# Bias rows kept on one partition and added, with the residual, by TensorE

## The chip, the cores and the metric

The kernel runs on one Trainium2 chip, the same program on all 8 cores. Each core computes one sample of the batch, and no core sends anything to another. The metric is the device time of the slowest core, in microseconds (us).

## The reference

The input x has shape (8, 128, 128): 8 samples, 128 tokens, 128 channels. Four layers follow one another. For one sample, with `ln` a LayerNorm without weights and `c` a condition vector of 128 channels:

```python
# layers 0 to 2: self attention, cross attention over 77 context tokens, MLP
x = x + g_sa * (self_attention(ln(x) * (1 + scale) + shift) @ w_so + b_so)
x = x + g_ca * (cross_attention(..., context)              @ w_co + b_co)
x = x + g_ff * (act(... @ w_m1 + b_m1)                     @ w_m2 + b_m2)
# gates, scales and shifts are rows of  silu(c) @ w_ada + b_ada  (layer 2: without silu)
# layer 0: no gate on the cross attention; layer 1: windows of 64 tokens, the 16 best keys
# of 77, a gated MLP; layer 2: rotary keys and a mask, no bias on w_so and w_co
# layer 3: attention over 77 prototypes, a router over 3 experts, a gated output
x = x + sigmoid(h_gate @ gate_w2 + gate_b2) * (sum_e p_e * expert_e(...) @ out_w + out_b)
```

Attention has 16 heads of 8 channels. All sums are float32.

## The kernel before

Everything of a sample fits on chip: X is one tile of 128 tokens (partitions) by 128 channels. The program is a list of eleven phases, `PHASES`: self, cross and GELU MLP (0 to 2), window, top-16 and gated MLP (3 to 5), rotary self, cross and GELU MLP (6 to 8), prototypes (9) and experts (10). For each engine a loop over the phases writes the engine's instructions in a fixed order, and semaphores join the engines; nothing is reordered, so an instruction that waits holds up all that stands behind it on its engine.

A phase 0 to 9 begins with a LayerNorm. `statistics` (VectorE) waits for `x_updated`, takes the statistics of X and adds epsilon; `norm` (GpSimd) raises to the power -0.5; `normalise` (VectorE, L1154) makes XN; `transpose_xn` (TensorE, L859) transposes it; `modulate` (VectorE, L1172 or L1162) makes HT. Then come the phase's own products. A head phase ends in `project_out`: a transpose of ON, a copy by ScalarE, and the product with the output weights (L1003) into the bank BY. An MLP phase ends in four products that add up in BY (L1017). Then `residual` (VectorE, L1390) adds that bank to X, or to XP where the projection has a bias. XP is X plus the bias row, made on GpSimd early in the phase by `with_bias`.

Between the end of one phase and the transpose of the next, TensorE does work that does not depend on X (`setup`: context keys, values, shifts and scales of later phases) and then a number of 128x512 products of zeros, `idle(n)` (L738), which keep its clock up. The numbers are fixed by hand in `IDLE`; for the LayerNorm of phases 1 to 8 they are 4, 4, 4, 5, 2, 1, 1, 1. A float32 product is two passes on TensorE, a transpose one. "A pair" below is the two passes of one product.

The bias rows of the output projections, of the gates and of the last layer (17 rows of 128) lie in one tensor in HBM. One DMA copies them to every partition (`ROWS_BC`, 1088 KB), a second one does the same with the router's three biases (`router_b`). Both are queued on SyncE's queue behind the largest part of layer 0's weights and ahead of the weights of layers 1 to 3. In phase 0 VectorE waits for both in `read_rows` (L1233), between two copies that the attention's end needs. The gates are made on TensorE by `setup_rows` (L850, with the condition broadcast over 128 columns) and the biases are added when VectorE reads the bank. In phase 0 `setup_rows` stands between the transposes of head group 1 and those of head group 2; in phases 3 and 6 it stands between `transpose_xn` and the projections of q, k and v. The value bias reaches the output through the output weights: its product (L853, L767) has 128 equal rows.

ScalarE has activation tables, and `preload` runs a one-element activation that makes it load the next one: in the attention before an MLP after the last copy, and after an MLP's last activation.

## Time and profile before

| | us |
|---|---|
| device time, median of 3 runs | 132.83 |
| lowest and highest of the runs | 132.32, 134.9 |
| span of the profiled execution, slowest core | 132.1 |
| spans of its 8 cores | 125.1 to 132.1 |
| TensorE busy (slowest core) | 111.6 |
| VectorE busy | 78.9 |
| ScalarE busy | 61.7 |
| GpSimd busy | 24.2 |

The profile is one execution apart from the three runs. It gives its time as the span from the first to the last instruction of a core; no time of its own around that is listed, and the median of the runs lies 0.7 us above the slowest core's span, the lowest run 0.2 us. Eight cores run the same program on data of the same shapes, so cores of one execution can be compared instruction by instruction: what one core has and another has not is due to when data arrived or to the clock. TensorE's busy time includes the products of zeros, so its share of 85% says little.

### The profile page before, as it was taken

The page shows a single profiled execution, that of the slowest core. Times are in us where ns is not written, and L with a number is a line of the kernel's source. Part 1 is how long each engine was busy: PE and PEld are TensorE (multiplying, and loading weights), DVE is VectorE, ACT ScalarE, POOL GpSimd, SP SyncE. Part 2 cuts the span into 40 slices and gives each one's busy share as a digit, 9 for nine tenths or more (in the row PEclk, how much of TensorE's full clock was granted, in tenths as well). Part 3 has the DMA queues.
Part 4 walks back from the last instruction along what each step waited for, and adds up shares of the span by engine and source line. Part 5 has one row for each costly group of instructions (what it writes and reads, how often), then busy time and mean ns, then how long its engine had stood idle before and what let it go on. Part 6 is the DMA issues. An engine that isn't in the chain of part 4 may idle for free.

```text
span 132.1 us, 2189 instructions; the slowest of 8 cores (125.1 to 132.1 us)
## 1 busy us (share of the span) xinstructions
PE 111.6 (85%) x738; PEld 69.0 (52%) x738; DVE 78.9 (60%) x322; ACT 61.7 (47%) x184; POOL 24.2 (18%) x46
## 2 busy tenths in 40 slices
PE   7799709999988997899966989967998998897991
PEld 2366405656654473565213556653465654585970
DVE  6568334245836378546999546747874684464362
ACT  4569500045862849303609451820970095471740
POOL 5100017110002209020082004018500100201000
PEclk9999975556999999999999999999999999999998
DMA  4698399999000000000000000000000000000000
GB/s 90 127 250 293 90 344 304 350 348 385 37 0 0 5 0 0 0 0 5 0 2 0 0 0 0 5 0 0 0 0 0 7 0 2 2 0 0 5 0 20
DMA packets 2032, 8.83 MB, mean 67 GB/s; under 512 B 612, under 2 KB 1380, under 8 KB 1380
## 3 DMA queue, kind: packets, MB, share of 16 engines
q1 hardware_dynamic: 1876, 8.62, 20.6%
q8 instruction: 6, 0.10, 0.3%
q10 hardware_dynamic: 144, 0.07, 0.2%
q14 instruction: 6, 0.05, 0.1%
HBM read 8.61 MB, written 0.07 MB: 66 GB/s over the span
## 4 chain that ended last, share of the span: by engine, by line
PE 27%; issue 20%; DVE 10%; ACT 6%; POOL 5%; POOLq 1%; DVEq 0%; ACTq 0%
PE PS L1025 2%; PE PS L738 2%; DVE left_a L1311 2%; PE PS L1017 2%; PE PS L1009 2%; PE PS L1058 1%; DVE top8a L1305 1%; ACT E L638 1%; ACT E L624 1%; ACT PT L645 1%; PE PS L859 1%; DVE left_b L1324 1%; POOL rstd L474 1%; POOL QZ L537 1%; ACT QZ L585 1%
## 5 line engine op out<-in xcount | busy, mean ns | idle before, releaser
L738 PE MATMUL PS<-zero_b 128*128 128x512 bf16 x70 | 24.4, 435 | 2.4 <-POOL zero_b L464 0.9
L624 ACT ACTIVATE E<-PS,MX 128x128 f32<-128x128 f32 (+2 forms) x48 | 12.0, 366 | 10.4 <-DVE MX L1292 10.3
L474 POOL TENSOR_TENSOR rstd<-var_eps,minus_half 128x1 f32<-128x1 f32 x10 | 5.5, 551 | 60.7 <-DVE var_eps L1149 60.7
L1292 DVE TENSOR_REDUCE MX<-PS 128x4 f32<-128x512 f32 (+2 forms) x20 | 11.0, 551 | 6.5 <-PE PS L938 6.1
L738 PEld LDWEIGHTS PS<-zero_b 128*128 128x128 bf16 x70 | 7.7, 126 | 10.7 <-issue 3.7
L585 ACT ACTIVATE QZ<-PS,FIRST 32x128 f32<-32x128 f32 x15 | 5.4, 359 | 15.1 <-PE PS L869 10.7
L956 PE MATMUL PS<-FIRST,E 128*77 128x128 f32 (+1 forms) x66 | 10.3, 282 | 2.3 <-ACT E L624 1.5
L956 PEld LDWEIGHTS PS<-FIRST,E 128*77 128x77 f32 (+1 forms) x66 | 7.4, 144 | 7.0 <-ACT E L624 4.1
L572 ACT ACT_TABLE_LOAD x8 | 10.3, 1283 | 0.1
L993 PE MATMUL PS<-FIRST,OT 128*128 128x128 f32 x24 | 5.1, 319 | 3.9 <-DVE OT L1348 3.9
L938 PE MATMUL PS<-KM,QZ 128*128 128x512 f32 (+1 forms) x18 | 7.4, 555 | 1.2 <-DVE KM L1219 0.9
L1154 DVE TENSOR_SCALAR XN<-X,mean_var,rstd 128x128 f32<-128x128 f32 x10 | 3.8, 383 | 6.7 <-POOL rstd L474 6.7
L1390 DVE TENSOR_TENSOR X<-XP,PS 128x128 f32<-128x128 f32 x7 | 2.0, 287 | 9.3 <-PE PS L1003 6.2
L660 ACT ACTIVATE ONT<-PS 128x128 f32<-128x128 f32 (+2 forms) x7 | 1.7, 262 | 12.0 <-PE PS L997 12.0
L645 ACT ACTIVATE PT<-PS 77x512 f32<-77x512 f32 (+2 forms) x10 | 5.9, 594 | 1.6 <-PE PS L956 1.6
L993 PEld LDWEIGHTS PS<-FIRST,OT 128*128 128x128 f32 x24 | 2.9, 149 | 5.8 <-DVE OT L1348 4.1
L938 PE MATMUL PS<-KMC,QZ 128*128 128x308 f32 x14 | 5.8, 572 | 0.0
L859 PE MATMUL PS<-FIRST,XN 128*128 128x128 f32 x10 | 3.3, 332 | 2.6 <-DVE XN L1154 2.5
L938 PEld LDWEIGHTS PS<-KM,QZ 128*128 128x128 f32 x18 | 3.3, 189 | 4.3 <-issue 2.2
L1344 DVE COPY PT<-PS 128x512 f32<-128x512 f32 (+2 forms) x8 | 4.9, 618 | 1.0 <-PE PS L956 0.9
L638 ACT ACTIVATE E<-PS,MX 128x77 f32<-128x77 f32 x16 | 3.9, 326 | 2.8 <-DVE left_a L1311 2.7
L1172 DVE TENSOR_SCALAR HT<-PS,PRM 128x128 f32<-128x128 f32 (+2 forms) x9 | 3.5, 394 | 2.9 <-PE PS L859 2.9
(231 smaller groups left out, 234.4 us busy)
## 6 DMA issues: line engine op xcount, KB each, us to landing
W<-in_w SPq DMA_DIRECT2D x1, 2052.5 KB, 27.6
W<-in_w SPq DMA_DIRECT2D x1, 1920.0 KB, 18.8
W<-in_w SPq DMA_DIRECT2D x1, 1600.0 KB, 21.9
W<-in_w SPq DMA_DIRECT2D x1, 1088.0 KB, 8.3
ROWS_BC<-in_rows SPq DMA_DIRECT2D x1, 1088.0 KB, 12.2
W<-in_w SPq DMA_DIRECT2D x1, 192.0 KB, 4.2
W<-in_w SPq DMA_DIRECT2D x1, 128.0 KB, 3.3
TABLES<-in_tables SPq DMA_DIRECT2D x1, 128.0 KB, 18.3
```

What stands on the lines that cost most here:

```text
L474: pool.tensor_tensor(rstd[:, :], var_eps[:, :], minus_half[:, :], ALU.pow).then_inc(rstd_done.sem, 1)
L572: act.activation(table_probe[:, 3 + p:4 + p], table_probe[:, 0:1], func)
L585: ins = act.activation(QZ[lo:hi, c, :], PS[lo:hi, BQ, 0:P], ACT.Identity, bias=vcol(l, "q" if kind in CTX else "qkv", 0, 1, lo, hi))
L624: ins = act.activation(dst[:, j, :], bank(c, j * n, j * n + n), ACT.Exp, bias=MX[:, c, j:j + 1])
L638: ins = act.activation(E1[:, c, j, :], bank(c, j * NC, j * NC + NC), ACT.Exp, bias=MX[:, c, j:j + 1])
L645: act.activation(dst, src, ACT.Copy).then_inc(pt_ready[c].sem, 1)
L738: pe.matmul(bank(at, 0, 512), zero_b[:, :].broadcast_to([P, P]), zero_b[:, :].broadcast_to([P, 512]), start=True, stop=True)
L938: ins = pe.matmul(bank(c, h0 * n, h1 * n), QZ[:, c, :], keys_of(p)[:, h0:h1, 0:n], start=kind not in (CROSS, ROPE), stop=True)
L956: ins = pe.transpose(bank(BT[c], j * P, j * P + P, n), E[:, c, j, 0:n], ident)
L993: pe.transpose(bank(c, P, 2 * P), OT[:, c, :], ident).then_inc(ot_done.sem, 1)
L1292: dve.tensor_reduce(MX[:, c, :], bank(c, 0, CH * n).rearrange("p (h k) -> p h k", h=CH), AX.X, ALU.max, negate=True).then_inc(max_done.sem, 1)
L1344: dve.tensor_copy(dst, src).then_inc(pt_ready[c].sem, 1)
```

## The change

All bias rows, the router's too, become one row on partition 0 (`ROWS1`, 8.7 KB), loaded by one DMA that is queued ahead of the masks and of the large weights. Both broadcast DMAs are gone. TensorE adds a bias with a product of a 1x128 tile of ones and the row: for the gates in `setup_rows`, for the output projections in `add_bias`, for the router and for the last gate (`gate2`). `carry_x` puts X into the bank BY by a product with the identity, the output projection adds to it, and `residual` is gone: the bank is the new x. `statistics` reads that bank, and ScalarE copies it to X (`save_x`) for `normalise`, which waits for it. `with_bias` and XP are gone from GpSimd. The table loads for and after an MLP move behind `save_x`. Two products of zeros at the end of a head phase are gone: `carry_x` and, where there is a bias, `add_bias` stand in their place. The value bias's products have one row instead of 128.

```diff
 SyncE:
             sp.dma_start(W[0][:, W0_QKV:W0_FIRST], w_dram[0][:, W0_QKV:W0_FIRST]).then_inc(loaded["w0_qkv"], 16)
+            sp.dma_start(ROWS1[:, :], rows).then_inc(loaded["rows"], 16)
             sp.dma_start(key_mask_u[:, 0, :], key_mask0).then_inc(loaded["masks"], 16)
...
             sp.dma_start(W[0][:, W0_FIRST:], w_dram[0][:, W0_FIRST:]).then_inc(loaded["w0"], 16)
-            sp.dma_start(ROWS_BC[:, :, :].rearrange("p r d -> p (r d)"), rows.partition_broadcast(P)).then_inc(
-                loaded["rows"], 16)
             sp.dma_start(CT[:, :], ctx_t).then_inc(loaded["context"], 16)
-            sp.dma_start(router_b[:, :], router_row.partition_broadcast(P)).then_inc(loaded["rows"], 16)
 ScalarE:
+            def save_x(p):
+                act.wait_ge(stats_done.sem, stats_done.count(p))
+                act.activation(X[:, :], bank(BY, 0, P), ACT.Copy).then_inc(x_saved.sem, 1)
...
+                if kind in NORMED and p > 0:
+                    save_x(p)
                 if p in QK_AT:
                     copy_qk(p)
+                if p > 0 and PHASES[p - 1] in MLPS:
+                    preload(ACT.Exp, p)
+                if kind in MLPS:
+                    preload({GELU: ACT.Gelu, GELUT: ACT.Gelu_apprx_tanh, GLU: ACT.Silu}[kind], p)
 TensorE, setup_rows:
-                ins = pe.matmul(bank(BSET, 0, n), condition(l).broadcast_to([P, P]), w(l, "gates", 0, n), start=True,
-                                stop=True)
+                pe.matmul(bank(BSET, 0, n), condition(l).broadcast_to([P, P]), w(l, "gates", 0, n), start=True,
+                          stop=False)
+                ins = pe.matmul(bank(BSET, 0, n), ones_f[:, :], row(ROW[l, "g_ff" if l == 0 else "gates"], NGATES[l]),
+                                start=False, stop=True)
                 if l < 2:
-                    ins = pe.matmul(bank(BSET, 384, 512), vcol(l, "qkv", 2).broadcast_to([P, P]), w(l, "so"),
-                                    start=True, stop=True)
+                    ins = pe.matmul(bank(BSET, 384, 512, 1), vcol(l, "qkv", 2), w(l, "so"), start=True, stop=True)
 TensorE:
+            def carry_x(p):
+                if p == 0:
+                    pe.wait_ge(loaded["x"], 16)
+                else:
+                    pe.wait_ge(x_saved.sem, x_saved.count(p))
+                pe.matmul(bank(BY, 0, P), ident, X[:, :], start=True, stop=False)
+
+            def add_bias(p):
+                wait_setup(pe, bias_folded, p)
+                wait_setup(pe, co_read, p)
+                pe.matmul(bank(BY, 0, P), ones_f[:, :], row(out_bias(p)), start=False, stop=False)
+
             def project_out(p):
+                carry_x(p)
                 pe.wait_ge(on_ready.sem, on_ready.count(p, 2))
                 pe.transpose(bank(BON, 0, P), ON[:, :], ident).then_inc(onT_done.sem, 1)
-                idle(1, BX)
+                if out_bias(p) is None:
+                    idle(1, BX)
+                else:
+                    add_bias(p)
...
             def mlp(p):
                 kind, l = PHASES[p], LAYER[p]
+                carry_x(p)
+                add_bias(p)
                 pe.wait_ge(h_ready.sem, h_ready.count(p))
...
+                pe.matmul(bank(BX, 0, P), ones_f[:, :], row(ROW[3, "gate2"]), start=True, stop=False)
                 pe.wait_ge(hidden_ready, 1)
-                pe.matmul(bank(BX, 0, P), HE[:, 0, :], w(3, "gate2"), start=True, stop=True).then_inc(gate2_done, 1)
+                pe.matmul(bank(BX, 0, P), HE[:, 0, :], w(3, "gate2"), start=False, stop=True).then_inc(gate2_done, 1)
...
-                    idle(1, BX)
                     project_out(p)
 VectorE:
-                    dve.wait_ge(x_updated.sem, x_updated.count(p - 1))
-                dve.bn_stats(stats[:, :], X[:, :]).then_inc(stats_done.sem, 1)
+                    dve.wait_ge(y_done.sem, y_done.count(p - 1))
+                    dve.bn_stats(stats[:, :], bank(BY, 0, P)).then_inc(stats_done.sem, 1)
...
             def normalise(p):
+                if p > 0:
+                    dve.wait_ge(x_saved.sem, x_saved.count(p))
...
-            def residual(p):
-                dve.wait_ge(xp_ready.sem, xp_ready.count(p))
-                dve.wait_ge(y_done.sem, y_done.count(p))
-                base = X if out_bias(p) is None else XP
-                dve.tensor_tensor(X[:, :], base[:, :], bank(BY, 0, P), ALU.add).then_inc(x_updated.sem, 1)
```

In `read_rows` the sum with the bias rows becomes a copy of the same size. In the router the first sum is gone (the bias is in the bank), and ScalarE's last tanh reads the bank of `gate2` without a sum ahead of it. The numbers in `IDLE` stay as they were.

## Rows read from the trace of the kernel before

**Rows 1.** The cores: span, and mean granted TensorE clock.

```profile
core 0: 125.1 us, clock 1.000
core 1: 132.1 us, clock 0.944
...
core 6: 126.2 us, clock 0.996
```

**Rows 2.** Timeline of core 1: start, duration, instruction, idle time before and its releaser.

```profile
12.23 0.60 PE L850 MATMUL PS<-W,silu_cond 128*128 128x256 f32 x2
...
18.70 0.42 DVE L1233 TENSOR_TENSOR GATES<-PS,ROWS_BC 128x256 f32<-128x256 f32 x1 [4.29 <-DMA router_b<-in_router_row]
...
40.51 0.35 DVE L1154 TENSOR_SCALAR XN<-X,mean_var,rstd 128x128 f32<-128x128 f32 x1 [0.66 <-POOL rstd L474]
```

**Rows 3.** Core 1, DMA issues: layer 0's large weights, size, us to landing.

```profile
W<-in_w SPq DMA_DIRECT2D x1, 1088.0 KB, 8.3
```

**Rows 4.** Core 1, busy time by stretch (windows): last columns clock, DMA share, GB/s.

```profile
18.70:32.00 13.30, 12.31 (x37) 7.29 (x38) 5.72 (x21) 3.01 (x11) 3.79 (x6) 0.50 0.99 346
```

**Rows 5.** Timeline of core 6, phase 0.

```profile
14.72 0.60 PE L850 MATMUL PS<-W,silu_cond 128*128 128x256 f32 x2
```

**Rows 6.** Timeline of core 0, phase 0, around the gates' product.

```profile
13.63 0.60 PE L850 MATMUL PS<-W,silu_cond 128*128 128x256 f32 x2
...
14.40 0.72 ACT L628 ACTIVATE E<-D 128x512 f32<-128x512 f32 x1
...
15.17 0.66 PE L963 MATMUL PS<-FIRST,E 128*128 128x128 f32 x4
...
15.73 0.41 DVE L1233 TENSOR_TENSOR GATES<-PS,ROWS_BC 128x256 f32<-128x256 f32 x1
```

**Rows 7.** Timeline of core 0, from the end of phase 1 to phase 2's transpose.

```profile
31.91 0.29 DVE L1390 TENSOR_TENSOR X<-XP,PS 128x128 f32<-128x128 f32 x1 [1.41 <-PE PS L1003]
...
32.24 0.29 DVE L1145 BATCH_NORM_STATS2 stats<-X 128x6 f32<-128x128 f32 x1
...
32.78 1.03 PE L738 MATMUL PS<-zero_b 128*128 128x512 bf16 x4
...
33.60 0.34 DVE L1154 TENSOR_SCALAR XN<-X,mean_var,rstd 128x128 f32<-128x128 f32 x1 [0.66 <-POOL rstd L474]
34.00 0.33 PE L859 MATMUL PS<-FIRST,XN 128*128 128x128 f32 x1 [0.18 <-DVE XN L1154]
```

**Rows 8.** Timeline of core 0, start of the MLP of phase 2.

```profile
34.16 0.38 PE L738 MATMUL PS<-zero_b 128*128 128x512 bf16 x1
34.37 0.41 DVE L1172 TENSOR_SCALAR HT<-PS,PRM 128x128 f32<-128x128 f32 x1 [0.42 <-PE PS L859]
...
34.83 1.16 PE L1009 MATMUL PS<-HT,W 128*128 128x128 f32 x8 [0.29 <-DVE HT L1172]
```

**Rows 9.** Timeline of core 0, from zeros to projections of phase 3.

```profile
38.29 1.04 PE L738 MATMUL PS<-zero_b 128*128 128x512 bf16 x4
...
39.23 0.33 PE L859 MATMUL PS<-FIRST,XN 128*128 128x128 f32 x1
...
39.40 0.81 PE L850 MATMUL PS<-W,silu_cond 128*128 128x384 f32 x2
39.60 0.60 DVE L1172 TENSOR_SCALAR HT<-PS,PRM 128x96 f32<-128x96 f32 x2 [0.42 <-PE PS L859]
...
40.27 0.48 PE L871 MATMUL PS<-HT,W 128*128 128x128 f32 x2
```

**Rows 10.** Timeline of core 0, phase 4: ones times a row of 308.

```profile
52.69 0.78 PE L905 MATMUL PS<-key_terms,ones_f 1*128 1x308 f32 x2
...
53.40 0.49 PE L869 MATMUL PS<-HT,W 128*128 128x128 f32 x2
```

**Rows 11.** Timeline of core 1, experts: ones times a row of 128.

```profile
125.90 0.48 PE L1055 MATMUL PS<-BEO,ones_f 1*128 1x128 f32 x2
...
126.32 0.71 PE L1058 MATMUL PS<-E2O,HE 128*128 128x128 f32 x4
```

More of the change, by code:

```diff
@@ L233, in build @@
         HT = sb("HT", [P, P])
-        XP = sb("XP", [P, P])
         QZ = sb("QZ", [P, NCH, P])
@@ L383, in build @@
         y_done = event("y_done", HEADS + MLPS)
-        x_updated = event("x_updated", HEADS + MLPS)
+        x_saved = event("x_saved", [kind for kind in NORMED if kind != SELF])
         ps_done = sem("ps_done")
@@ L1210, in add_bias_row @@
             def add_bias_row(l, name):
-                row = ROWS_BC[:, ROW[l, name], :]
-                return dve.tensor_tensor(row, bank(BSET, 384, 512), row, ALU.add)
+                bias = row(ROW[l, name])
+                return dve.tensor_tensor(bias, bank(BSET, 384, 512, 1), bias, ALU.add)
             def mask_heads(dst, keys, bias, n, h0=0, h1=CH):
@@ L1229, in read_rows @@
                 wait_setup(dve, rows_done, p)
-                if l == 0:
-                    dve.wait_ge(loaded["rows"], 32)
-                n, at = NGATES[l], ROW[l, "g_ff" if l == 0 else "gates"]
-                ins = dve.tensor_tensor(GATES[:, l, 0:n, :], bank(BSET, 0, n * P).rearrange("p (j d) -> p j d", d=P),
-                                        ROWS_BC[:, at:at + n, :], ALU.add)
+                n = NGATES[l]
+                ins = dve.tensor_copy(GATES[:, l, 0:n, :], bank(BSET, 0, n * P).rearrange("p (j d) -> p j d", d=P))
                 if l < 2:
@@ L1515, in _ @@
                     glu(p)
-                if kind in HEADS + MLPS:
-                    residual(p)
                 if kind == PROTO:
@@ L1604 @@
     out = nc.dram_tensor("out", (P, P), mybir.dt.float32, kind="ExternalOutput").ap()
-    build(nc, aps["first"], aps["x"], aps["ctx"], aps["tables"], aps["rows"], aps["router_row"], aps["key_mask0"],
-          aps["key_mask2"], aps["self_mask"], [aps[f"w{l}"] for l in range(4)], out)
+    build(nc, aps["first"], aps["x"], aps["ctx"], aps["tables"], aps["rows"], aps["key_mask0"], aps["key_mask2"],
+          aps["self_mask"], [aps[f"w{l}"] for l in range(4)], out)
     maps = [{"in_" + name: arr for name, arr in {**shared, **one}.items()} for one in own]
```

85 lines of the change are left out of this document (32 added, 53 removed).

## The prediction

> **What bounds the kernel now.** I read the cores first. The same program takes 125.1 us on core 0 and 132.1 us on core 1, whose mean granted clock is 0.944 where core 0 has 1.000 [rows 1]. The metric is the slowest core, so the question is what core 1 has that core 0 has not. The timeline answers it. Core 1 reaches the gates' product at 12.23 us, earlier than core 0 at 13.63; but VectorE then stands still for 4.29 us in phase 0, until the bias rows and the router's row are there, and reads the gates at 18.70 where core 0 reads them at 15.73, with no wait [rows 2, 6]. The releaser named there is the router's row, the last of what stands in the queue behind the 1088 KB of weights, which took 8.3 us to land themselves [rows 3]. A stretch-by-stretch view then shows the second part of the bill. TensorE had nothing to do in that wait, and its granted clock is 0.50 all the way from 18.70 to 32 us [rows 4]: 1.2 GHz instead of 2.4. So core 1, 1.40 us ahead at the gates' product, is 2.97 us late at the gates' read and 6.91 us late at the XN of phase 2 (40.51 against 33.60) [rows 2, 7]. The wait cost 4.37 us and the clock 3.94 us, and the rest of the program runs level: 6.91 us is the difference of the spans but for 0.1. The same view of the other cores has a wait of 1.5 to 4.4 us in cores 2, 3, 5 and 7; none of it in 0, 4 and 6.
>
> A core without that wait runs 111.5 us from the gates' product to its end: 125.1 less 13.63 on core 0, 126.2 less 14.72 on core 6 [rows 1, 5, 6]. So I count with two sums: what the change does to these 111.5 us, and which core comes latest to the gates' product. Past that point the chain of waits goes through all engines in turn. At the phase boundaries VectorE and GpSimd hold it, elsewhere mostly TensorE and ScalarE.
>
> **The wait for the rows.** It goes, on all cores. The row is 8.7 KB and is queued ahead of the 1088 KB of weights, and TensorE's own product waits for those weights anyway. No gap of TensorE remains that was as long as core 1's, so the clock has no cause to fall. The new DMA issue is about 0.4 us on SyncE and delays masks and weights by that. The weights landed 8.3 us after an issue at 3.3, so at 11.6; 12.0 is still before 12.23. The masks are converted by VectorE ahead of the first keys; I take 0.1 us, with 0 and 0.4 as ends. Core 1 would then end about 2.5 us before core 6. **Core 6 is the slowest core after the change**: it loses no wait, since it had none. Most of what the slow cores gain is therefore not seen in the metric; 132.1 can fall to 126.2 at most by this part, 5.9 us.
>
> **What the boundaries gain.** On every core the residual goes: from its start to that of the statistics is 0.33 us [rows 7]. The statistics then read the bank. A two-scalar operation of VectorE takes 0.41 from the bank (HT) and 0.34 from X (XN) [rows 7, 8], a copy shows no difference; I take 0.29 us gained, between 0.26 and 0.33. `save_x` is off the path: it starts with the end of the statistics and needs some 0.3 us of ScalarE, while XN follows the statistics by 1.07 us (32.53 to 33.60) [rows 7]. The table loads that move behind it (1.5 us) end ahead of their use in every phase; the closest is phase 3, with 0.4 us to spare.
>
> The Trainium skill speaks against this step: its page VectorE: DVE Perf Modes, section on the TRN2 errata, gives a fixed term of 58 cycles from SBUF and 120 from PSUM. By that, an estimate, each of nine statistics costs 65 ns more, and the sum below would be 0.2 us higher.
>
> But a boundary gains only where TensorE is free for the transpose sooner. The zeros are fixed in number; four of them take 1.03 us and a single one 0.38 [rows 7, 8], so each holds TensorE for (1.03 - 0.38) / 3 = 0.22 us and the rest is its last result on its way. At phase 2 the four start at 32.78, TensorE is free at 33.64, the transpose begins at 34.00: 0.36 us of room, all of the gain comes through [rows 7]. At phase 3 it is 38.29 plus 0.86, which is 39.15, against 39.23: room for 0.07 [rows 9]. The same reading at the other seven gives 0.50 (phase 1), 0 (phase 4, where TensorE itself is last), 0.18 (phase 5), over 1 (phase 6), 0.25 (phase 7), 0.51 (phase 8), 0.58 (phase 9, of which the router's bias takes some 0.25). In phase 8 XN also took 0.12 us longer because GpSimd made XP beside it. Sum: four times 0.29, and 0.07, 0, 0.18, 0.25, 0.41: **2.07 us**.
>
> **What the bias rows cost.** The price of ones times a row comes from two places: 308 columns hold TensorE for 0.71 us (52.69 to 53.40) [rows 10], 128 columns for 0.42 (125.90 to 126.32) [rows 11]. A line through both gives 0.83 us for 384 and 0.63 for 256 columns. The lower end is the price of a full product with as many columns: a pair of 384 and one of 128 together hold TensorE from 39.40 to 40.27, 0.87 us, so 0.65 for the 384, 0.43 for 256 and 0.22 for the 128 [rows 9]. I take the line, since these are the same kind of instruction.
>
> - Phase 3: HT is ready at 40.20, and TensorE starts the key projection at 40.27, straight behind its gate products [rows 9]. Nothing hides 0.83 us more. Phase 6 is alike without the row of 128: 0.83. Behind both stand the projections, and for these all other engines.
> - Phase 0: 0.63 us more between the two sets of transposes. The last set started at 15.17, freed by the exponential that ended at 15.12; TensorE would otherwise have come to it 0.02 to 0.1 earlier [rows 6]. I take 0.61.
> - The MLPs: from the single block of zeros (34.16, free at 34.38) to the first product at 34.83 TensorE has 0.45 us [rows 8]. X takes 0.22 and the row 0.42, so 0.19 are left over; three times, 0.57.
> - `project_out`: X stands where a block of zeros of the same length stood, and the row (0.42) has the 0.6 us in which ScalarE copies ON. Nothing.
> - `gate2`: TensorE runs without a gap through the experts to the end, so 0.42 us. The router's shorter chain on VectorE hides behind that.
>
> Sum: 0.83 + 0.83 + 0.61 + 0.57 + 0.42 = **3.26 us**. With full-product prices it is 0.65 + 0.65 + 0.43 + 0 + 0.22 = 1.95.
>
> **The sum.** Core 6: 126.2 - 2.07 + 3.26 + 0.1 = 127.5 us of span. The median of the runs stands 0.7 over the profiled span; I add that: **128.2 us**, 3.5% faster than 132.83. With the cheap ends it is 126.2 - 2.3 + 1.95 + 0.7 = 126.6. About 2% is what a measurement of this kernel can tell from no change: 130.2.
>
> **The rivals.** *Rows nearly free* (0.2): TensorE runs the one-row products as fast as full ones and part of them in gaps. For it: the bf16 mask rows of one partition show no extra. Against it: rows 10 and 11. 125.5 to 127.2 us, 126.6 its centre.
>
> *The clock falls on some core all the same* (0.17): blocks of zeros are replaced by one-row passes, and eight cores must all stay up. The price is that of core 1, 3.9 us [rows 2, 4, 7]. On a core that starts early it ends at 12.23 + 111.5 + 1.3 + 3.9 + 0.7 = 129.6, on core 6 at 132.1. Half and half.
>
> *The wait moves to the weights* (0.03): if what held up the rows was the queue itself and now falls on the 1088 KB, TensorE waits at the gates' product instead, by some 2 to 3 us, on the cores that are early. They end near 14.7 + 111.5 + 1.3 + 0.7 = 128.2, like core 6; so the forecast would stand and its reason not.
>
> *Slower than before* (0.05): the same fall of the clock twice on the latest core, once because one-row passes replace zeros around the layer 0 outputs, once in the long search of phase 4, in which TensorE lives on zeros and the new order comes in at another moment. Core 6 then takes 127.5 + 7.8 + 0.7 = 136.0. It decides from the second fall on: with one, the core is still at 132.1, level with before. Core 0 has one-row passes at both places of rows 10 and 11 without a fall, which speaks against it.
>
> A page speaks to the first rival. The Trainium skill, TensorE: Matmul & The Clock Gate, section Why this matters for your kernels, says that a product with a short contraction takes the same time as a full one. By it the sum would be the cheap one, 126.6; the rows show 0.2 us more a pair.
>
> **How the numbers follow.** The forecast has 0.55, rows nearly free 0.2, one fall 0.17, moved wait 0.03, slower 0.05. Faster by over 2%: 0.55 + 0.2 + 0.03 and half of 0.17 less a remainder for cores that start later than core 6: 0.83. Slower by over 2%: 0.04. Within: 0.13. The range runs from 125.4, the cheap sum on a slowest core that starts like core 0 (1.1 earlier), to 130.8, past the fall on an early core.
>
> **What would show it.** Right: no wait for a DMA at the gates' read, granted clock 1.00 on all cores after the start, the key projection of phases 3 and 6 some 0.8 us later behind the transpose, boundaries 0 to 0.3 us shorter and the transpose of phases 3 and 4 unmoved, 0.42 us more ahead of the last gate. Wrong: a core whose clock falls between 14 and 34 us; a wait of TensorE for weights at the gates' product; ones times a row at 0.22 us; XN waiting for ScalarE; a start of the slowest core much unlike 14.72 at the gates' product, since that time is not set by the change.

## The result, and the profile after

The changed kernel takes 135.02 us (median of 21 runs, 132.87 to 137.59), the kernel before 132.83 us in 21 runs beside it. The ratio is 1.010, 95% interval 1.006 to 1.015: 1% slower, which is within the 2% of no change. The forecast was 128.2 us, with a range of 125.4 to 130.8. All ratios here leave out runs that the chip's state disturbed, so they can differ from the ratio of two medians (1.016 here).

The cores after, as in [rows 1]:

```profile
core 0: 129.8 us, clock 0.965
core 1: 128.1 us, clock 0.970
...
core 4: 131.4 us, clock 0.968
```

Core 1 lost its 4.4 us wait and the low clock behind it [rows 2, 4]: 132.1 became 128.1. But core 0, which had had no wait, went from 125.1 to 129.8. Every core has become slower by itself, and five of them (0, 1, 3, 4, 5) lose another 1.2 to 2.6 us to the clock.

To see where, I laid the phases side by side: from the start of XN in one phase to that in the next, on a core whose clock did not fall. The first column runs from the gates' product of phase 0 to the XN of phase 1, the last from the XN of phase 9 to the end. The same phase mostly agrees within 0.03 us between such cores; in phases 0 and 1 a few are 0.1 to 0.2 longer. All kernels of this study are in it; their edits come below.

| us | 0 | 1 | 2 | 3 | 4 | 5 | 6 | 7 | 8 | end | sum |
|---|---|---|---|---|---|---|---|---|---|---|---|
| before | 7.38 | 12.60 | 5.23 | 12.77 | 21.40 | 6.54 | 16.36 | 11.75 | 5.36 | 12.10 | 111.5 |
| after | 7.93 | 12.34 | 6.39 | 13.70 | 21.40 | 6.58 | 16.96 | 11.49 | 5.20 | 12.96 | 115.0 |
| e2 bias row later | 7.92 | 12.34 | 5.53 | 13.69 | 21.40 | 6.47 | 16.95 | 11.48 | 5.38 | 12.96 | 114.1 |
| e3 zeros back | 8.05 | 12.45 | 6.27 | 13.75 | 21.52 | 6.44 | 16.95 | 11.48 | 5.19 | 12.96 | 115.1 |
| e4 before, rows early | 7.38 | 12.60 | 5.24 | 12.77 | 21.40 | 6.54 | 16.36 | 11.74 | 5.36 | 12.12 | 111.5 |
| e5 full rows | 7.73 | 12.34 | 5.15 | 13.50 | 21.40 | 6.30 | 16.56 | 11.49 | 4.99 | 12.30 | 111.8 |
| e6 bank as x | 7.40 | 12.28 | 5.04 | 12.66 | 21.40 | 6.30 | 16.04 | 11.48 | 5.03 | 12.13 | 109.8 |
| e7 fewer zeros | 7.39 | 12.29 | 5.04 | 12.46 | 20.96 | 6.15 | 16.05 | 11.48 | 5.04 | 12.14 | 109.0 |
| e8 full rows, early | 7.73 | 12.34 | 6.20 | 13.50 | 21.40 | 6.30 | 16.56 | 11.48 | 4.92 | 12.34 | 112.8 |
| e9 gates one row | 7.92 | 12.33 | 5.15 | 13.69 | 21.40 | 6.30 | 16.96 | 11.49 | 4.99 | 12.33 | 112.6 |
| e10 bank, all full | 7.39 | 12.29 | 5.03 | 12.46 | 20.83 | 6.15 | 16.05 | 11.48 | 5.04 | 10.93 | 107.7 |
| e11, e12: 32, 64 rows | 7.40 | 12.29 | 5.03 | 12.47 | 20.97 | 6.15 | 16.05 | 11.49 | 5.04 | 12.10 | 109.0 |

The change adds 3.5 us to every core, where the forecast had 1.3. Four places in the trace after show it.

Phase 2, timeline of core 0, beside [rows 8]:

```profile
34.80 0.41 DVE L1188 TENSOR_SCALAR HT<-PS,PRM 128x128 f32<-128x128 f32 x1 [0.60 <-PE PS L852]
...
35.13 0.53 DVE L1236 SCALAR_TENSOR_TENSOR KMC<-PS,FIRST 128x308 f32<-128x308 f32 x1
35.57 0.28 DVE L1221 COPY VC<-PS 77x128 f32<-77x128 f32 x1
35.77 0.27 DVE L1228 TENSOR_TENSOR ROWS<-PS,ROWS 1x128 f32<-1x128 f32 x1
...
36.19 0.45 PE L1000 MATMUL PS<-ROWS,ones_f 1*128 1x128 f32 x2 [0.99 <-DVE ROWS L1228]
36.57 1.16 PE L1022 MATMUL PS<-HT,W 128*128 128x128 f32 x8
```

HT is ready at 35.2, and the fc1 products could begin. They begin at 36.57, because `add_bias` is queued ahead of them on TensorE and waits for a bias row. VectorE makes that row (L1228) only after HT, KMC and VC. In the kernel before, GpSimd waited for it, and nobody waited for GpSimd yet.

Phases 0 and 3, timelines of core 0, beside [rows 6] and [rows 9]:

```profile
14.13 0.69 PE L844 MATMUL PS<-ROWS,ones_f 1*128 1x256 f32 x2
...
14.76 0.38 PE L847 MATMUL PS<-W,FIRST 128*1 128x128 f32 x2
15.06 0.66 PE L949 MATMUL PS<-FIRST,E 128*128 128x128 f32 x4
```

```profile
41.02 0.81 PE L842 MATMUL PS<-W,silu_cond 128*128 128x384 f32 x2
41.76 0.91 PE L844 MATMUL PS<-ROWS,ones_f 1*128 1x384 f32 x2
42.59 0.38 PE L847 MATMUL PS<-W,FIRST 128*1 128x128 f32 x2
```

Read the distance from one start to the next, not the durations, which overlap. The one-row pairs hold TensorE for 0.63 (256 columns) and 0.83 us (384), as forecast. But L842, a product that was there before, now takes 0.74 to the next start; a pair of that length took 0.65 [rows 9]. The product ahead of a one-row product pays 0.09 us too.

The same lines show a price that the forecast had not counted. The value bias's product (L847) now gives one row where it gave 128, and takes 0.30 us to the next start; it is 0.31 in e5 below, where the product ahead is a full one. In the kernel before it took 0.23, core 0:

```profile
14.06 0.39 PE L853 MATMUL PS<-W,FIRST 128*128 128x128 f32 x2
14.29 0.60 PE L956 MATMUL PS<-FIRST,E 128*128 128x128 f32 x4
```

End, timeline of core 2, beside [rows 11]; first the statistics and XN (VectorE), then TensorE at the router and at the last gate:

```profile
114.01 0.30 DVE L1159 BATCH_NORM_STATS2 stats<-PS 128x6 f32<-128x128 f32 x1 [1.39 <-PE PS L1030]
...
115.45 0.35 DVE L1170 TENSOR_SCALAR XN<-X,mean_var,rstd 128x128 f32<-128x128 f32 x1 [0.74 <-POOL rstd L473]
```

```profile
115.53 0.38 PE L820 MATMUL PS<-ROWS,ones_f 1*128 1x3 f32 x2
115.84 0.49 PE L1038 MATMUL PS<-FIRST,W 128*128 128x128 f32 x2
116.17 0.27 PE L852 MATMUL PS<-FIRST,XN 128*128 128x128 f32 x1
...
121.88 0.49 PE L1067 MATMUL PS<-W,HE 128*128 128x128 f32 x2
122.30 0.48 PE L1069 MATMUL PS<-BEO,ones_f 1*128 1x128 f32 x2
```

The statistics take 0.30 us from the bank and took 0.29 from X [rows 7]. XN starts 1.44 us behind them, where it was 1.36: GpSimd's wait is 0.74 in place of 0.66. XN is ready at 115.8, yet its transpose begins at 116.17: TensorE is still busy with the router's bias and the pair behind it. At the last gate the pair of W and HE (L1067) takes 0.42 to the next start, twice the 0.22 of such a pair between full ones.

Last the clock. Windows of core 4, phase 4; columns: busy time of TensorE, its weight loads, VectorE, ScalarE and GpSimd, then granted clock, DMA share, GB/s:

```profile
52.00:54.00 2.00, 1.89 (x16) 1.31 (x14) 0.63 (x3) 0.41 (x3) 0.45 (x1) 1.00 0.00 0
54.00:56.00 2.00, 2.00 (x10) 1.05 (x10) 0.62 (x3) 0.00 (x0) 0.10 (x1) 0.65 0.00 0
56.00:58.00 2.00, 2.00 (x5) 0.68 (x4) 0.86 (x2) 0.00 (x0) 0.00 (x0) 0.50 0.00 0
```

The clock goes from 1.00 to 0.50 (2.4 to 1.2 GHz) between 54 and 56 us, though TensorE was busy there: 1.89 and 2.00 of 2.00 us. It had been less busy a little earlier, 1.73 from 50 to 52 and 1.07 from 46 to 48; but core 0, whose clock held there, shows 1.62 and 1.08 in the same two stretches. Phase 4 takes 24.0 us on cores 3, 4 and 5, and 21.4 on the others. A core that is busy on paper can fall all the same; behind the wait for the rows [rows 4] it had been idle.

### The profile page after: what moved, and what is told of

The parts are those of the page before. It is cut to its first block, busy times and chain, and to the rows that moved or that the text cites. A ratio compares the mean times of both kernels' runs of the same rounds, so it can differ in the third digit from the quotient of the medians.

```text
span 131.4 us, 2238 instructions; the slowest of 8 cores (128.1 to 131.4 us)
## 1 busy us (share of the span) xinstructions
PE 117.1 (89%) x770; PEld 74.4 (57%) x770; DVE 76.0 (58%) x311; ACT 64.1 (49%) x193; POOL 21.2 (16%) x39
## 4 chain that ended last, share of the span: by engine, by line
PE 67%; DVE 16%; ACT 11%; issue 3%; POOL 1%; DVEq 0%; ACTq 0%; POOLq 0%
PE PS L729 8%; ACT E L612 7%; PE PS L931 6%; PE PS L949 4%; PE PS L980 4%; PE PS L1038 4%; PE PS L747 3%; PE PS L1030 3%; PE PS L1022 2%; PE PS L1000 2%; PE PS L1014 2%; DVE left_a L1323 2%; PE PS L986 2%; PE PS L844 2%; PE PS L956 2%
## 5 line engine op out<-in xcount | busy, mean ns | idle before, releaser
L729 PE MATMUL PS<-zero_b 128*128 128x512 bf16 x60 | 19.5, 435 | 2.3 <-POOL zero_b L463 0.9
L729 PEld LDWEIGHTS PS<-zero_b 128*128 128x128 bf16 x60 | 6.0, 117 | 10.0 <-issue 3.5
L1159 DVE BATCH_NORM_STATS2 stats<-PS 128x6 f32<-128x128 f32 x9 | 2.7, 299 | 12.6 <-PE PS L1014 8.1
L931 PE MATMUL PS<-KM,QZ 128*128 128x512 f32 (+1 forms) x18 | 8.3, 617 | 0.9 <-DVE KM L1235 0.9
L560 ACT ACTIVATE X<-PS 128x128 f32<-128x128 f32 x9 | 2.5, 278 | 9.0 <-DVE stats L1159 9.0
L931 PEld LDWEIGHTS PS<-KM,QZ 128*128 128x128 f32 x18 | 3.9, 230 | 4.5 <-issue 2.4
L980 PE MATMUL PS<-PT,VC 77*32 77x128 f32 x96 | 4.7, 282 | 0.6 <-ACT PT L633 0.6
L638 ACT ACTIVATE PT<-PS 77x256 f32<-77x256 f32 (+2 forms) x12 | 3.7, 360 | 2.8 <-PE PS L956 2.5
L931 PE MATMUL PS<-KMC,QZ 128*128 128x308 f32 x14 | 5.1, 511 | 0.0
```

The source lines that it names most:

```text
L729: pe.matmul(bank(at, 0, 512), zero_b[:, :].broadcast_to([P, P]), zero_b[:, :].broadcast_to([P, 512]), start=True, stop=True)
L931: ins = pe.matmul(bank(c, h0 * n, h1 * n), QZ[:, c, :], keys_of(p)[:, h0:h1, 0:n], start=kind not in (CROSS, ROPE), stop=True)
L980: ins = pe.matmul(PS[32 * j:32 * j + 32, c, 0:P], vals[0:n, CH * c + j, :], PT[0:n, c, j, :], start=True, stop=True, skip_group_check=True)
```

## The experiments

**e1: the kernel before again.** This gives the noise of the method and more cores to read.

> The kernel before, once more, for the spans and clocks of its eight cores in many executions. Theory A (the slowest core is one that waited for the bias rows and then ran at the low clock): in each execution the slowest core has 129 to 132 us and a mean clock of 0.94 to 0.97, and some cores have 125 to 126 us at 0.99 or more. Theory B (the profiled execution was unlucky, most executions are limited by something else): slowest cores with a clock above 0.98, or all eight within 2 us.

Measured: 132.06 us, ratio 0.994 (0.989 to 0.999). In its twelve executions the slowest core took 128.8 to 133.8 us at a mean clock of 0.916 to 0.970, much as Theory A has it but with lower ends. An interval that misses 1 by so little with the same program says how far to trust half a per cent. The gates' product begins between 11.7 and 16.1 us over all profiles here, and which core is late changes from execution to execution. The 111.5 us behind it were there again.

A late start is a matter of TensorE's pace. Here are two projections ahead of the gates' product in the kernel before, on core 6, the late one of the forecast, and then on core 1:

```profile
7.04 0.63 PE L876 MATMUL PS<-HT,W 128*128 128x128 f32 x2
7.47 0.63 PE L889 MATMUL PS<-W,HT 128*128 128x128 f32 x2
```

```profile
6.78 0.39 PE L876 MATMUL PS<-HT,W 128*128 128x128 f32 x2
7.00 0.39 PE L889 MATMUL PS<-W,HT 128*128 128x128 f32 x2
```

The pair takes 0.43 us to the next start on core 6 and 0.22 on core 1, and the ten score products behind them are busy for 5.89 and 3.71 us. That looks like the low clock, but the granted clock reads 1.00 on both there, so it isn't shown.

**e2: the MLP's bias product behind fc1.**

```diff
 mlp(p):
     carry_x(p)
-    add_bias(p)
     pe.wait_ge(h_ready.sem, ...)
     for j in range(HID): ... fc1 ...
+    add_bias(p)
```

> The changed kernel with the bias row of an MLP added behind its four first products instead of ahead of them. Theory A (TensorE waits there for VectorE to have read layer 1's bias product, 0.99 us in phase 2, and the products behind it wait too): phase 2 from XN to XN falls from 6.39 to 5.3 us, phases 5 and 8 stay within 0.1, each core is 1.1 us shorter and the median time 1 us lower than that of the changed kernel. Theory B (phase 2 is longer by the price of the two products themselves): 6.2 us or more, and no change of the time.

Measured: phase 2 fell from 6.39 to 5.53 us, so the wait was worth 0.86; phase 8 rose by 0.17, since there the bias had stood in a gap. The sum of a core fell from 115.0 to 114.1. The time did not: 135.18 us, ratio 1.012 (1.002 to 1.022). The clock fell on seven of eight cores, on six of them at the end. Windows of core 4 (TensorE busy, clock, DMA share, GB/s):

```profile
118.00:120.00 2.00, 2.00 (x16) 1.00 0.00 0
120.00:122.00 2.00, 2.00 (x10) 0.65 0.00 0
```

TensorE is again full when the clock goes. Phase 2 once more, where the bias product (L1000) now stands between full ones:

```profile
35.53 1.16 PE L1021 MATMUL PS<-HT,W 128*128 128x128 f32 x8
36.62 0.48 PE L1000 MATMUL PS<-ROWS,ones_f 1*128 1x128 f32 x2
37.03 0.71 PE L1030 MATMUL PS<-WG0m,G 128*128 128x128 f32 x4
```

**e3: the products of zeros back.** If the padding that the change took away kept the clock up, it should help.

```diff
 project_out(p):
+    idle(1, BX)
     carry_x(p)
     ...
-    if out_bias(p) is None:
-        idle(1, BX)
-    else:
+    idle(1, BX)
+    if out_bias(p) is not None:
         add_bias(p)
```

> The changed kernel with the two products of zeros at the end of every head phase put back beside the new products. Theory A (the clock falls at the start of phase 4 because these zeros are gone): the fall near 54 us, in three of eight cores of the changed kernel, is seen in at most one; phase 4 takes 21.4 us everywhere and the median is 2 us lower. Theory B (the fall comes from elsewhere): it stays at a rate of two to four cores in eight, with phase 4 at 23.9 us there, and the time is within 0.5 us of the changed kernel's.

Measured: 133.54 us, ratio 1.009 (1.006 to 1.013). Phase 4 took 21.52 us on all eight cores, with no fall in it, but two cores fell at the end and one in phase 6, and the zeros cost 0.1 us in phases 0, 1 and 4. The ratio is that of the changed kernel, though the median is 1.5 us lower. In the executions that the ratios count, the mean clock is under 0.95 on 2 of 72 cores here and on 9 of 72 of the changed kernel, so the zeros may have spared some falls; whether they mattered for phase 4 is left open by one profile. They are not what made the kernel slower.

**e4: the kernel before with its rows split.** Only the wait for the rows is taken away. The five rows of layer 0 (320 KB) go ahead of the 1088 KB of weights, the other twelve behind layer 1's weights.

```diff
+    sp.dma_start(ROWS_BC[:, 0:5, :]..., rows[0:5 * P].partition_broadcast(P)).then_inc(loaded["rows0"], 16)
     sp.dma_start(W[0][:, W0_FIRST:], ...)
-    sp.dma_start(ROWS_BC[:, :, :]..., rows.partition_broadcast(P)).then_inc(loaded["rows"], 16)
     sp.dma_start(W[1][:, :], ...)
+    sp.dma_start(ROWS_BC[:, 5:, :]..., rows[5 * P:].partition_broadcast(P)).then_inc(loaded["rows"], 16)
```

> The kernel before, with the five bias rows that layer 0 needs in a broadcast DMA of their own (320 KB) ahead of layer 0's large weights, the other twelve and the router's row behind layer 1's weights. Theory A (the wait and the clock that falls behind it are what sets the slowest core): no wait for rows in phase 0 on any core, spans 125 to 127.5 us, median 4 to 5 us under the kernel before, ratio 0.96 to 0.97. Theory B (the clock falls on some core of eight in any case, at one place or another): the wait is gone, but the slowest core still has a mean clock of 0.97 or less and the median falls by 0 to 2 us.

Measured: 130.0 us, ratio 0.980 (0.972 to 0.988). No core waits for rows, and the phases are those of before. So the wait was worth 2.7 us of the median. The forecast had up to 5.9, from one execution in which the cores without a wait reached 126.2 at most. Here the spans are 124.9 to 128.1: cores that begin late take the place of the cores that waited, and two fell (phase 6 of core 2, phase 4 of core 6). The 320 KB may also have given some of the gain back, since they now go ahead of the weights. The gates' product begins at 13.4 to 15.1 us in place of 12.2 to 14.7, and core 2 waits for those weights:

```profile
15.05 0.70 PE L852 MATMUL PS<-W,silu_cond 128*128 128x256 f32 x2 [1.18 <-DMA W<-in_w]
```

**e5: the same products over 128 rows.** This is e2, but the bias rows stand on partition 0 of a table whose other 127 partitions are zero, and the ones on partition 0 of a 128x128 tile. GpSimd zeroes the table first, so the rows' DMA moves from SyncE's queue to ScalarE's, behind that.

```diff
-        ROWS1 = sb("ROWS1", [1, NROW * P + NE])
+        ROWS1 = sb("ROWS1", [P, NROW * P + NE])
+        ones_first = sb("ones_first", [P, P])
 add_bias(p), and so for the gates, the router and gate2:
-    pe.matmul(bank(BY, 0, P), ones_f[:, :], row(out_bias(p)), start=False, stop=False)
+    pe.matmul(bank(BY, 0, P), ones_first[:, :], rows_all(out_bias(p)), start=False, stop=False)
```

> The changed kernel with the MLPs' bias product behind the fc1 products, and every one-row bias product made a product over 128 rows: the bias rows stand on partition 0 of a table of 128 partitions whose others are zero, and the ones stand on partition 0 of a 128x128 tile. Theory A (a contraction over one row is itself dear, and a stretch of such products leaves TensorE's clock to fall): the pair of 384 columns of the self phases falls from 0.83 us towards the 0.65 us of a full pair of that length, the gates' 256-column pair from 0.62 to about 0.45, the fall at the end of the kernel goes on most cores, and the median falls to about 132.5. Rival B (the price is that of float32 columns, however many rows they contract, and the clock falls for something else): the pairs keep their 0.62 to 0.83 us, falls come as often as in the kernel with the bias product moved behind fc1 alone, and the median stays at 134.5 to 136.

Measured: 129.64 us, ratio 0.988 (0.980 to 0.997), against 1.012 for e2. A product with 128 times as much to contract is the cheaper one: the ratios are 0.024 apart, or 3.2 us of the whole, and the medians 5.5. Phase 2 shows how:

```profile
36.11 1.16 PE L1031 MATMUL PS<-HT,W 128*128 128x128 f32 x8
37.11 0.39 PE L1010 MATMUL PS<-ROWS,ones_first 128*128 128x128 f32 x2
37.33 0.83 PE L1040 MATMUL PS<-WG0m,G 128*128 128x128 f32 x6
```

The fc1 products take 1.00 us to the bias pair's start in place of 1.09, the pair 0.22 in place of 0.41; phase 2 as a whole is 0.38 shorter, so some 0.1 is left for what stands behind. Over the program this is 114.1 less 111.8, 2.3 us on each core. Between the start and the kernel's last microseconds no core's clock fell, with the same columns in the same order; by the ratios 0.9 us is left for those falls. They are rarer, not gone: this profile is of the fastest of six executions, and in each of the other five some core has a mean clock of 0.957 or 0.958, where no core of this profile is under 0.979. The time lies 2.1 us above the slowest core's span in e5, e8 and e9, and 1.8 in the other kernels; why is open. The window of core 0 where core 4 of e2 fell:

```profile
120.00:122.00 2.00, 2.00 (x14) 1.00 0.00 0
```

**e6: the other half of the change, alone.** e4, and of the change the bank as x: the identity product, LayerNorm on the bank, `save_x`, the moved table loads. GpSimd still adds the bias from rows on all partitions, so the identity product carries XP where there is a bias. In an MLP `carry_x` stands behind fc1 and replaces no zeros.

```diff
 project_out(p), mlp(p):
-    idle(1, BX)
+    carry_x(p)
-    pe.matmul(bank(BY, 0, P), ONT[:, :], wo, start=True, stop=True)
+    pe.matmul(bank(BY, 0, P), ONT[:, :], wo, start=False, stop=True)
 statistics(p):
-    dve.bn_stats(stats[:, :], X[:, :])
+    dve.bn_stats(stats[:, :], bank(BY, 0, P))
```

> The kernel before, with its rows' transfer split as in the run before this one, and of the change only its second half: TensorE carries x into the bank of each output projection by an identity product that stands in the place of two products of zeros, LayerNorm reads that bank, ScalarE writes X, and VectorE's residual add is gone. The bias is still added by GpSimd from rows on all partitions. Theory A (the boundaries gain what the missing residual add took, about 0.28 us, where no product of zeros holds TensorE longer): phases 1, 2, 6, 7 and the end shorter by 0.2 to 0.3 us each, phases 3, 4, 5 and 8 by 0 to 0.25, about 1.5 to 2 us per core in all, so 128 to 128.7 us where the split alone gave 130.0. Rival B (TensorE's identity product and the fixed zeros take the room, and the clock falls oftener with less padding): phases change by less than 0.1 us each or phase 4 and the end gain 1.3 to 2.6 us on some core, and the median is 130 to 131.

Measured: 126.86 us, ratio 0.968 (0.958 to 0.978). The sum of a core falls by 1.7 us, from 111.5 to 109.8: phases 1, 2, 5, 6, 7 and 8 by 0.2 to 0.3 each, phase 3 by 0.1, phases 0 and 4 and the end by nothing. One core's clock fell at the end. The median is below the 128 to 128.7 expected; by the ratios 1.6 us separate it from e4, as the phases say. Phase 0 shows no gain because here the identity product waits for GpSimd, core 2:

```profile
17.70 0.49 PE L1012 MATMUL PS<-XP,FIRST 128*128 128x128 f32 x2 [0.55 <-POOL XP L515]
```

The changed kernel carries X there and has no such wait.

**e7: fewer zeros ahead of the transpose in phases 3, 4 and 5.**

```diff
-"norm": {1: 4, 2: 4, 3: 4, 4: 5, 5: 2, ...}
+"norm": {1: 4, 2: 4, 3: 3, 4: 3, 5: 1, ...}
```

> The kernel of the run before this one, with fewer products of zeros ahead of the LayerNorm's transpose in phases 3, 4 and 5 (3, 3 and 1 in place of 4, 5 and 2). Theory A (these products stand in the way once VectorE is earlier): phases 3, 4 and 5 are each shorter by 0.1 to 0.25 us and the clock holds; 0.3 to 0.6 us per core. Rival B (they keep TensorE's clock up through the phase behind them): phase 4 shows 24 us in place of 21.4 on more cores than in the run before this one, and the median is 1 to 2.5 us longer.

Measured: 126.4 us, ratio 0.965 (0.956 to 0.975). The three phases are 0.20, 0.44 and 0.15 us shorter. No clock fell in this profile. Between e6 and e7 the whole time shows no certain difference, the phases do.

**e8: full rows, but the bias product ahead of fc1.** With after, e2 and e5 this completes a square: place against rows.

```diff
 mlp(p), from e5:
     carry_x(p)
+    add_bias(p)
     ... fc1 ...
-    add_bias(p)
```

> The changed kernel with the bias products over 128 rows (zeros on 127 partitions, as in the run with full rows), but the MLPs' bias product where the change put it, ahead of the fc1 products. It parts the two costs. Theory A (the one-row contraction brings the clock falls and the dearer pairs, the place of the MLP's bias product only its wait): phase 2 is 6.2 us again, phase 5 about 6.4 and phase 8 about 4.8, the time from the gates' product to the end is 112.5 us against 111.8 with the bias product behind, no core falls in phase 4 or at the end, and the median is 130.2 to 130.8. Rival B (the wait of 1 us in phase 2 leaves TensorE idle and the clock falls behind it): falls in phase 4 on one to three cores as in the changed kernel, and the median is 132 to 134.

Measured: phase 2 is 6.20, the sum of a core 112.8, 1.0 over e5, and no clock fell in the profile, the wait of 1 us notwithstanding. The median is 131.8 us, between what the two theories expected; the ratio is 0.991 (0.986 to 0.996), 0.3% over that of e5, which the intervals don't separate. The profile is again of the fastest execution. In eight of the twelve the slowest core has a mean clock of 0.970 or 0.971, under the 0.986 that is the least here, so the clock does fall on some core in most of them; where, no trace shows. So the square reads: place 0.9 to 1.0 us a core either way, rows 2.2 to 2.3 us a core either way, and falls much more often with one row.

**e9: the gates over one row again.** From e5, only the three gates' bias products (256, 384, 384 columns) go back.

```diff
-    ins = pe.matmul(bank(BSET, 0, n), ones_first[:, :], rows_all(...), ...
+    ins = pe.matmul(bank(BSET, 0, n), ones_f[:, :], row(...), ...
```

> The kernel with full rows and the bias product behind fc1, but the gates' bias products of phases 0, 3 and 6 (256, 384 and 384 columns) over one row again. Theory A (every one-row product costs its own 0.1 to 0.2 us, and what stands just behind a run of them falls): phase 0, 3 and 6 are each longer by 0.15 to 0.25 us than with full rows, the other phases as there, a fall in phase 4 or 6 shows on no to two cores, none at the end; median 130.3 to 131.5. Rival B (the gates' products alone bring all the falls): the median is 133 or more, with the end low on some cores too. Rival C (the falls come from the one-row products at the end and in the MLPs alone): 129.7 to 130.3 and no fall.

Measured: 130.88 us, ratio 0.993 (0.987 to 0.999). Phases 0 and 3 are 0.19 longer each, phase 6, where full products stand on both sides, 0.40. The clock fell on five cores, three in phase 4, one in phase 6 and one in phase 0; none at the end, where the products are full. Core 1 in phase 4:

```profile
62.00:64.00 2.00, 1.27 (x7) 1.00 0.00 0
64.00:66.00 2.00, 1.19 (x4) 0.84 0.00 0
```

That fall is of the other kind, in the search of phase 4 with TensorE partly idle, over 20 us behind the gates' products. It was there in one core of before and of e4 too. That the gates' rows made falls more frequent is borne out by the other executions: in those that the ratios count, the mean clock is under 0.975 on 22 of 64 cores, and on 6 of 80 of e5 and e8.

The fall in phase 0, on core 5, comes behind a wait of TensorE, not behind one-row products alone; phase 0 takes 9.40 us there and 7.92 elsewhere. From 16 to 18 us its granted clock is 0.50. The gates' product:

```profile
13.64 0.70 PE L852 MATMUL PS<-W,silu_cond 128*128 128x256 f32 x2 [1.23 <-DMA ROWS<-in_rows]
```

The changed kernel's profile has no such wait, which points at e5's new queue for the rows. e8 waits too, 0.88 us on its core 3, without a fall. In the whole time the intervals don't separate e9 from e5.

**e10: the one-row products that were there before, made full.** From e7, the experts' bias rows (three pairs of 128 columns) and the key terms of phase 4 (one pair of 308).

```diff
-    pe.matmul(bank(e, 0, P), ones_f[:, :], BEO[0:1, e, :], start=True, stop=False)
+    pe.matmul(bank(e, 0, P), ones_first[:, :], BEO[:, e, :], start=True, stop=False)
-    pe.matmul(bank(0, 0, CH * n), ones_f[:, :], key_terms[:, :, :], start=True, stop=False)
+    pe.matmul(bank(0, 0, CH * n), ones_first[:, :], key_terms[:, :, :], start=True, stop=False)
```

> The fastest version so far (the bank as x, fewer zeros) with the one-row products that the kernel before has too made products over 128 rows: the experts' bias rows at the end and the key terms of phase 4 (308 columns). Theory A (the price is in the contraction over one row): the end is shorter by 0.1 to 0.3 us, phase 4 by 0.1, and falls behind them are rarer; median 125.8 to 126.3 against 126.4. Rival B (only products fed from the new table are dear): end and phase 4 as they were, within 0.05 us.

Measured: 124.92 us, ratio 0.950 (0.939 to 0.961), the fastest of all. The end is 1.2 us shorter, not 0.1 to 0.3. The expectation counted the pairs and not their neighbours. e7 and then e10, TensorE on core 0:

```profile
117.21 0.39 PE L1074 MATMUL PS<-W,HE 128*128 128x128 f32 x2
117.53 0.48 PE L1076 MATMUL PS<-BEO,ones_f 1*128 1x128 f32 x2
117.94 0.71 PE L1079 MATMUL PS<-E2O,HE 128*128 128x128 f32 x4
118.58 0.48 PE L1076 MATMUL PS<-BEO,ones_f 1*128 1x128 f32 x2
```

```profile
117.31 0.39 PE L1082 MATMUL PS<-W,HE 128*128 128x128 f32 x2
117.53 0.39 PE L1084 MATMUL PS<-BEO,ones_first 128*128 128x128 f32 x2
117.76 0.61 PE L1087 MATMUL PS<-E2O,HE 128*128 128x128 f32 x4
118.21 0.39 PE L1084 MATMUL PS<-BEO,ones_first 128*128 128x128 f32 x2
```

From start to start: the pair ahead 0.32 against 0.22, the bias pair 0.41 against 0.23, the four products between two bias pairs 0.64 against 0.45. So a one-row pair between full products costs about 0.1 us ahead, 0.19 itself and 0.1 behind, 0.39 in all; three of them make the 1.2. Phase 4 fell from 20.96 to 20.83. Two cores had a low clock at or in phase 4 (22.05 and 22.89 us).

**e11 and e12: 32 and 64 rows.** e10 with these contractions cut to fewer partitions.

```diff
-    pe.matmul(bank(e, 0, P), ones_first[:, :], BEO[:, e, :], start=True, stop=False)
+    pe.matmul(bank(e, 0, P), ones_first[0:32, :], BEO[0:32, e, :], start=True, stop=False)
```

> The kernel of the run before this one (experts' bias rows and key terms over 128 rows), with the two contractions cut to 32 rows. Theory A (what costs is that the product spans few partitions, and the passes behind it pay for the change back): an expert's four products behind its bias pair begin 1.06 us apart as with one row, not 0.67 us, and the end is 12.1 us, not 10.9; median 125.8 to 126.4. Rival B (only a single row is dear): end 10.9 us and median 124.9.

> The same with 64 rows. Theory A (the price comes with any product that spans fewer partitions than its neighbours): the experts begin 1.06 us apart and the end is 12.1 us. Rival B (the price is that of products within 32 partitions; the products over 77 rows in the trace run at the pace of full ones): 0.67 us apart, end 10.9 to 11.0 us, median 124.9.

Measured: 125.46 us, ratio 0.946 (0.936 to 0.957), with 32 rows, and 126.0 us, 0.952 (0.940 to 0.964), with 64: no certain difference from e10 in the whole time. The phases are certain: end 12.1 us in both, where e10 has 10.93, and phase 4 20.97. e11 on core 0 and e12 on core 2:

```profile
116.00 0.48 PE L1084 MATMUL PS<-BEO,ones_first 32*128 32x128 f32 x2
...
117.05 0.48 PE L1084 MATMUL PS<-BEO,ones_first 32*128 32x128 f32 x2
```

```profile
116.83 0.48 PE L1084 MATMUL PS<-BEO,ones_first 64*128 64x128 f32 x2
...
117.89 0.49 PE L1084 MATMUL PS<-BEO,ones_first 64*128 64x128 f32 x2
```

1.06 us from expert to expert, as with one row. The price is not that of a single row but of a product over 64 partitions or fewer among products over 128. Products over 77 rows pay next to nothing. In e7 fourteen of them take 1.64 us to the next start, on core 0 below; the fourteen over 128 rows just before take 1.61.

```profile
115.57 1.81 PE L1046 MATMUL PS<-PWT,VWH 77*128 77x128 f32 x14
117.21 0.39 PE L1074 MATMUL PS<-W,HE 128*128 128x128 f32 x2
```

## Why the prediction was wrong

**The clock, and it weighed most.** The step said: no gap of TensorE remains, "so the clock has no cause to fall". It fell with TensorE's records full. In the profiles of the three kernels with all one-row products (after, e2, e3) it fell between the start and the last microseconds on 15 of 24 cores; in e5 and e8, the same with full rows, on 0 of 16; in the kernel before, its repeat and e4 on 4 of 24, apart from those behind the wait for rows. The executions that the ratios count say the same, less sharply. A mean clock under 0.975, which no profiled core without such a fall has, stands on 80 of 160 cores of after, e2 and e3, on 6 of 80 of e5 and e8, and on 5 of 32 of e4. So full rows bring the falls back to what they are without new products, not to none. The rival *the clock falls on some core all the same* had named one-row passes and got 0.17; it gave 129.6 to 132.1 us, and even that was short, since it stood on the wrong sum of work. The argument against, core 0 having such passes at both places of [rows 10, 11] without a fall, took a few among many full ones for a sign about many more.

**The price of a one-row product: its own part right, the neighbours missed.** The line through [rows 10, 11] gave 0.83 us for 384 columns and 0.63 for 256, and both were measured. What stood unseen in those same rows is that the products ahead and behind are slower too, by 0.1 us each. In the forecast project_out was free and the router's bias fitted its gap; the end in fact rose by 0.86 where the 0.42 of the last gate was counted. In all, one row in place of full ones costs 2.3 us a core (e2 against e5). The change would have added 0.3 us a core with full rows and the later place. The value bias's product with a single row of output was put at nothing and is dearer too: in phase 0 of the changed kernel 0.30 us in place of 0.23.

**The MLPs: a wait that was not looked for.** The step compared how long TensorE is free (0.45 us) with how long the products take (0.64) and found 0.19 over. It didn't ask when the row is written. In phase 2 the row comes behind HT, KMC and VC on VectorE, and TensorE waits 0.99 us. 0.19 was forecast there; moving the product behind fc1 gave 0.86 back (e2), and moving it ahead again cost 1.05 (e8).

**What the wait for the rows was worth.** Gone on all cores, as forecast. But "132.1 can fall to 126.2" read one execution: e4 gives 2.7 us of the median, since the slowest of eight cores is then one with a late start or a fall of its own. Core 6 was not the slow core by nature.

**From the span to the time.** I added 0.7 us, the median less the profiled span. Each run since lists both: the time lies 1.8 us above the slowest core's span in the same execution (2.1 in e5, e8 and e9). 0.7 came out because the profiled execution was itself slower than the median. This alone puts the forecast 1.1 us too low.

**What held.** The wait went, and in the changed kernel's profile no wait for the weights took its place. The boundaries gained 1.7 us of the 2.07 forecast, by e6: 0.2 to 0.3 us where TensorE had room, little in phase 3 and nothing in phase 4. e7 shows that the zeros stood in the way there. The difference to 2.07 is phase 0, whose 0.29 is missing in e6 for the wait on XP that the changed kernel does not have. `save_x` and the table loads held nobody up: XN still waits for GpSimd.

The statistics took 0.30 us from the bank and 0.29 from X. By the Trainium skill, VectorE: DVE Perf Modes, section on the TRN2 errata, the forecast had put them, as an estimate, at 65 ns more; the trace does not bear that out. The forecast's sum had counted 0.04 of it, 0.29 in place of 0.33.

The Trainium skill, TensorE: Matmul & The Clock Gate, section Why this matters for your kernels, has it that a single product with a short contraction takes the time of a full one. By e7, e11 and e10 it doesn't in this kernel: 0.41 us for a pair of 128 columns over 1 or 32 rows, against 0.23 over 128. The Trainium skill, TensorEngine Tiling (Array Packing), section Tiling Modes, states that changing the tiling mode drains TensorE, and its modes are of 128, 64 and 32 rows. That the price sits on both sides of such a product, is the same at 1, 32 and 64 rows and is absent at 77 agrees with it. That a drain is what happens no record here shows.

**The sum again.** 115.0 us of work, a gates' product at 13.8 and 2.6 us of low clock make the 131.4 us of core 4; with 1.8 us around it that is 133.2, the time of that execution. Against before, the median has the rows' wait (minus 2.7) and the work (plus 3.5); the remaining 1.4 of the 2.2 us are left for the clock. By the ratio the whole is 1.4 us and 0.6 is left.

Against the forecast, the median is 6.8 us too long. Of these 2.2 are work (3.5 for 1.3) and 1.1 the step from span to time. The remaining 3.5, an estimate from what is left over, are the clock and late starts on the slowest core. 2.0 of them were there without a new product: e4's 130.0, less 1.8, against 126.2.

**Open.** Why TensorE's clock falls while its records show it full. The runs show that products over few partitions make these falls frequent, but not how; in the one pair of cores compared, the one that fell had not been idle longer. Whether e10's falls in phase 4 come from e7's fewer zeros is open too: e7 and e11 had none with the same zeros, e12 two.

## What to carry to other kernels

Price an added TensorE product by the distance between the starts of its neighbours, not by its own, and keep products over 64 partitions or fewer out of a stream of full ones: padded with zeros to 128 rows, the same bias cost up to 0.39 us less each time, and the clock fell more rarely. Ask of an operand that is moved to an engine in order not only whether the engine has a gap but when the operand is written. And judge a metric that takes the slowest of eight cores by several executions: a wait on some of them was worth less than half of what one profile showed. Nor is one profile enough to say that a clock holds: those of e5 and e8 showed no fall, and other executions of the same kernels did.

## What the runs showed of the hardware that I had not expected

- A pair of float32 products of 128 columns takes 0.22 to 0.23 us from start to start over 128 rows and 0.41 over 1, 32 or 64, with 0.1 us more in the products on each side.
- The granted clock fell to 0.50 with TensorE's records 1.89 to 2.00 of 2.00 us busy, and phase 4 of three cores took 24.0 us in place of 21.4.
- Statistics of 128x128 float32 took 0.30 us from a PSUM bank and 0.29 from SBUF.
- A product of 128x128 float32 that gives one row of output took 0.30 us to the next start, and 0.23 with 128 rows of output.
- The fastest version (bank as x, rows split, fewer zeros, full rows) takes 124.92 us, 0.950 of the kernel before.
